# An eigenvalue stage on one core: tiled adjacency load, another order of the squarings' products, and vector products on VectorE

## The chip, the cores and the metric

The kernel runs on one core of a Trainium2 chip. The metric is the device time of one execution in microseconds (us), median of the runs. [...]

## The reference, cut to what matters

The program is a chain of four graph layers over x (16 x 512 x 128) with one 512 x 512 adjacency. Only the first thing that the first layer does matters here: the largest eigenvalue of the adjacency, which scales it ahead of the first product.

```python
    def _L0_gnn_ref(x, L, adjacency, Wc, bc, g1, ...):          # L and adjacency are both adj
        eig = jnp.linalg.eigvalsh(L)
        lam_max = eig[-1] + 1e-08
        L_norm = 2.0 * L / lam_max - jnp.eye(N, dtype=L.dtype)
        xp = jnp.einsum('mn,bnf->bmf', L_norm, x)
        h = xp @ Wc + bc
        ...
    x = _layernorm(x + _L0_gnn_ref(x, adj, adj, ...), axis=-1)
    x = _layernorm(x + _L1_gnn_ref(...)); x = _layernorm(x + _L2_gnn_ref(...)); x = _layernorm(x + _L3_gnn_ref(...))
```

## The kernel before, in words

All five engines run hand-written instruction streams; semaphores alone set the order between them, and each engine works through its own stream in order. Nothing of the later layers can start before `lam_ready` (the eigenvalue), so the stage described here stands alone at the front of the program.

- **Loading.** SP issues one DMA of the whole adjacency into `adjR` (L381; four blocks of 128 rows), then ten small column vectors (L387), eleven token rows of 512 bytes into one partition (L389), x and the weights, and last x again for later layers (`X`, L407). All go through SP's queue in that order.
- **Start.** PE transposes the 16 blocks of 128x128 into banks 0 to 3 (L465, recorded at L458), then waits for all 21 small rows, transposes the column vectors (L467) and spreads the token rows over all partitions with three products from a one-row operand (L469), then spreads the trace (L472). ACT copies the column vectors and the spread rows first (L834, L836) and the transposed adjacency `adjT` after them (L840). DVE takes the trace, adds `adjR` and `adjT` block by block into `Ba` (L1081) and a shift on the diagonal (L1082).
- **Squarings.** `square` runs 13 times (`SQUARINGS`): two in f32 (`FULL`), then ten from fp32r buffers `Ra` and `Rb` and a last one from the same that is written back in f32 to `Bb`. Each is 16 products (m, k): block row m of the result goes to bank m, and product (m, k) reads block k of the source alone. Rows 0 and 1 of the result are finished as the 7th and 8th product, row 2 as the 12th, row 3 as the 16th. ACT copies rows 0 and 2 out of their banks (L846), DVE rows 1 and 3 (L1103), each with a scale that DVE works out from a trace: four diagonal reductions (L1053), a sum (L1095), a product with `ones` on PE that stands after row 2 (L510), and four tiny operations (L1108 to L1113), one squaring ahead. Between the second and third squaring the result is cast to fp32r (L865 on ACT, L1137 on DVE).
- **Weights.** In squarings 2 to 10 PE turns one group of four 128x128 weight blocks at the end (L519, recorded at L458) and ACT copies it out (L854).
- **Vectors.** From the last square `Bb`, DVE sums its rows to `y0` (L1141), PE forms `y0`ᵀ·Bb as one row (L528), ACT copies that row to `yrow` (L870), PE turns it back into a column (L532), DVE copies it to `y0` (L1143), PE forms `y0`ᵀ·adjT (L536), DVE takes two dot products on one partition (L1144 to L1148), PE spreads them (L542), and DVE divides (L1150 to L1157). Four products of the first batch with `adjT` stand around the dot products on PE (L540, L545), four with `lamI` after them (L550). ACT's copy of that sum (L894) opens the first layer proper.

The products of a squaring, and the wait for source blocks, read:

```python
                for k in ks:
                    have((2 * base + k // 2 + 1, 0) if k % 2 == 0 else (0, 2 * base + k // 2 + 1))
                    ins = mm(bank[m][:, :], src[:, k, m * P:(m + 1) * P], src[:, k, :], start=k == 0, stop=k == NT - 1)
                return ins

            part(0, (0, 1, 2))
            part(1, (0, 1, 2))
            part(0, (3,)).then_inc(s["squared"], 1)
            part(1, (3,)).then_inc(s["squared"], 1)
            part(2, range(NT)).then_inc(s["squared"], 1)
```

## Time and profile before

| | us |
|---|---|
| median of 3 runs (lowest to highest) | 1426.05 (1425.17 to 1431.98) |
| the profiled execution | 1427.93 |
| its span, first to last instruction | 1426.2 |
| first product of the first squaring | 18.42 |
| last product of the last squaring ends | 96.15 |
| sum with `lamI` ends, ACT's copy starts | 117.06, 117.08 |

PE is busy for 88% of the span, DVE for 67%, ACT for 63%, POOL for 22%; the chain that ended last is 64% PE, 14% ACT, 13% DVE. These are averages over all layers; the change lies in the first 117 us, so the chain, the order in time and the granted clock of that stretch are what is read. In the rows of the chain, a piece is a start, a length and what ran; "issue" is time in which the engine waited for nothing that the profile shows. An f32 product is recorded as two passes of TensorE, so "x8" in such a row is four products; an fp32r product is one.

### The profile page before, as it was taken

The page shows a single profiled execution, that of the slowest core. Times are in us where ns is not written, and L with a number is a line of the kernel's source. Part 1 is how long each engine was busy: PE and PEld are TensorE (multiplying, and loading weights), DVE is VectorE, ACT ScalarE, POOL GpSimd, SP SyncE. Part 2 cuts the span into 40 slices and gives each one's busy share as a digit, 9 for nine tenths or more (in the row PEclk, how much of TensorE's full clock was granted, in tenths as well). Part 3 has the DMA queues.
Part 4 walks back from the last instruction along what each step waited for, and adds up shares of the span by engine and source line. Part 5 has one row for each costly group of instructions (what it writes and reads, how often), then busy time and mean ns, then how long its engine had stood idle before and what let it go on. Part 6 is the DMA issues. An engine that isn't in the chain of part 4 may idle for free.

```text
span 1426.2 us, 24935 instructions
## 1 busy us (share of the span) xinstructions
PE 1253.1 (88%) x8321; PEld 952.3 (67%) x8321; DVE 950.0 (67%) x2838; ACT 898.7 (63%) x1770; POOL 315.5 (22%) x491
## 2 busy tenths in 40 slices
PE   7986878999999999999998758989998889769997
PEld 3663666666666666766666426787677668339997
DVE  4553567776767777666775536779787779565554
ACT  1330567767776776767777417777877668556663
POOL 0001022221222222122221211000000055525553
PEclk9996899999999999999999889999999989889999
DMA  8002222122222211222210000000000000000111
GB/s 231 19 1 62 60 76 59 50 53 53 60 66 66 55 49 50 52 59 66 59 47 14 1 7 0 1 0 1 1 1 1 1 1 1 1 0 16 31 31 45
DMA packets 47696, 51.63 MB, mean 36 GB/s; under 512 B 9031, under 2 KB 27646, under 8 KB 47614
## 3 DMA queue, kind: packets, MB, share of 16 engines
q1 hardware_dynamic: 46846, 49.54, 13.3%
q10 hardware_dynamic: 768, 1.05, 0.3%
q8 instruction: 45, 0.74, 0.2%
q14 instruction: 37, 0.30, 0.1%
HBM read 12.81 MB, written 4.19 MB: 12 GB/s over the span
## 4 chain that ended last, share of the span: by engine, by line
PE 64%; ACT 14%; DVE 13%; issue 5%; POOL 2%; SPq 1%; DMA 1%; DVEq 0%; ACTq 0%; POOLq 0%
PE bank L458 9%; PE bank L688 8%; PE bank L500 5%; PE bank L594 4%; PE bank L555 4%; ACT arena L945 3%; PE bank L821 3%; PE bank L574 3%; PE bank L711 2%; PE bank L665 2%; PE bank L712 2%; PE bank L713 2%; PE bank L785 2%; PE bank L786 2%; PE bank L784 2%
## 5 line engine op out<-in xcount | busy, mean ns | idle before, releaser
L458 PEld LDWEIGHTS bank<-ident,arena 128*128 128x128 f32 x1488 | 185.6, 146 | 136.3 <-issue 80.9
L458 PE MATMUL bank<-ident,arena 128*128 128x128 f32 x1488 | 232.3, 285 | 49.1 <-POOL arena L1575 9.2
L1237 DVE CUSTOM_DVE_ANT_0 arena<-bank,maskb 128x512 f32<-128x512 f32 x256 | 171.3, 684 | 99.1 <-PE bank L574 98.9
L886 ACT ACTIVATE arena<-arena,negmax 128x512 f32<-128x512 f32 x256 | 183.6, 717 | 56.6 <-DVE negmax L1237 55.7
L574 PE MATMUL bank<-Ks,Qs 128*128 128x512 f32 x256 | 141.3, 553 | 18.8 <-ACT arena L891 13.2
L945 ACT ACTIVATE arena<-bank,lbias 128x512 f32<-128x512 f32 (+1 forms) x252 | 142.2, 652 | 19.4 <-PE bank L723 12.1
L688 PE MATMUL bank<-adjT,arena 128*128 128x512 f32 x256 | 130.6, 610 | 14.5 <-DVE arena L1316 14.5
L711 PE MATMUL bank<-rounded,Qs 128*128 128x512 f32 (+1 forms) x252 | 96.5, 383 | 25.5 <-DVE ag L1326 25.5
L1504 POOL TENSOR_SCALAR vpe<-mv 128x4 f32<-128x4 f32 x64 | 16.9, 264 | 458.1 <-DVE mv L1185 458.1
L891 ACT ACTIVATE arena<-bank 128x512 f32<-128x512 f32 x128 | 76.3, 596 | 31.1 <-PE bank L458 31.1
L712 PE MATMUL bank<-ag,Qs 128*128 128x512 f32 (+1 forms) x252 | 93.3, 370 | 0.0
L713 PE MATMUL bank<-rounded,Qs 128*128 128x512 f32 (+1 forms) x252 | 93.1, 369 | 0.0
L891 ACT ACTIVATE spread<-bank 128x512 f32<-128x512 f32 x112 | 66.5, 594 | 31.2 <-PE bank L458 31.1
L574 PEld LDWEIGHTS bank<-Ks,Qs 128*128 128x128 f32 x256 | 49.7, 194 | 41.3 <-ACT arena L891 17.2
L711 PEld LDWEIGHTS bank<-rounded,Qs 128*128 128x128 f32 x252 | 48.0, 190 | 42.3 <-DVE ag L1326 32.6
L688 PEld LDWEIGHTS bank<-adjT,arena 128*128 128x128 f32 x256 | 46.5, 196 | 37.5 <-issue 18.6
L984 ACT ACTIVATE arena<-arena,negmax,rstd 128x128 f32<-128x128 f32 x128 | 52.7, 482 | 27.2 <-POOL negmax L1569 25.8
L1506 POOL TENSOR_TENSOR rstd<-vpe,halves 128x4 f32<-128x4 f32 x64 | 66.4, 1037 | 5.4 <-POOL vpe L1504 0.2
L952 ACT ACTIVATE arena<-arena 128x512 f32<-128x512 f32 (+1 forms) x72 | 42.9, 604 | 36.1 <-DVE arena L1362 31.9
L1326 DVE TENSOR_TENSOR ag<-H,rounded 128x512 fp32r<-128x512 f32 (+1 forms) x72 | 54.4, 758 | 10.4 <-POOL rounded L1550 5.7
L1181 DVE BATCH_NORM_STATS2 st<-arena 128x6 f32<-128x128 f32 x256 | 55.8, 281 | 7.8 <-POOL arena L1533 6.2
L1192 DVE SCALAR_TENSOR_TENSOR arena<-arena,mv,rowB 128x128 f32<-128x128 f32 x192 | 54.7, 348 | 1.7
(293 smaller groups left out, 3045.3 us busy)
## 6 DMA issues: line engine op xcount, KB each, us to landing
Qs<-q_high SPq DMA_DIRECT2D x128, 64.0 KB, 2.0
Qs<-q_low SPq DMA_DIRECT2D x128, 64.0 KB, 2.0
Ks<-k_high SPq DMA_DIRECT2D x120, 64.0 KB, 2.0
Ks<-k_low SPq DMA_DIRECT2D x120, 64.0 KB, 2.0
arena<-in_x SPq DMA_DIRECT2D x16, 256.0 KB, 2.8
out<-arena SPq DMA_DIRECT2D x16, 256.0 KB, 2.3
arena<-in_adj SPq DMA_DIRECT2D x1, 1024.0 KB, 5.2
Ks<-k_high ACTq DMA_DIRECT2D x8, 64.0 KB, 2.0
```

The costliest lines, as they stand in the source:

```text
L458: ins = tr(dst[:, t * P:(t + 1) * P], src(t), ident[:])
L500: ins = mm(bank[m][:, :], src[:, k, m * P:(m + 1) * P], src[:, k, :], start=k == 0, stop=k == NT - 1)
L574: mm(bank[n % 4][:, :], Qs[p][:, h, t * P:(t + 1) * P], Ks[p][:, h, :], start=True, stop=True) \
L688: ins = mm(bank[GB][:, :], uT[:, t, :], adjT[:, t, :], start=t == 0, stop=t == NT - 1)
L711: mm(o, Wih_high[:, wn, :], x_high[p][n % 2][:, cw], start=True, stop=False)
L712: mm(o, Wih_high[:, wn, :], x_low[p][n % 2][:, cw], start=False, stop=False)
L713: ins = mm(o, Wih_low[:, wn, :], x_high[p][n % 2][:, cw], start=False, stop=t == 0)
L886: go(prob[n % 4], prob[n % 4], ACT.Exp, bias=negmax[p][:, n:n + 1], scale=-1.0, accum_out=sums[p][:, n:n + 1]).then_inc(s["probs_ready"], 1)
L891: go(probT[t % 2][h], bank[n % 4][:, :], ACT.Copy).then_inc(s["probT_by_act"], 1)
L945: go(G[p][n % 2][:, g, 0:nb * w], bank[4 * p + g][:, 0:nb * w], ACT.Tanh if g == 2 else ACT.Sigmoid, bias=lbias[:, (k - 1) * 4 + g:(k - 1) ...
L1237: v.tensor_tensor_reduce(out=prob[n % 4], in0=bank[n % 4][:, :], in1=maskb[:, tasks[n][0], :], scale=1.0, scalar=3.0e38, op0=ALU.add, op1= ...
L1506: g.tensor_tensor(rstd[q][:], vpe[q][:], halves[:, 0:NT], ALU.pow).then_inc(s[done], 1)
```

## The change

The adjacency comes in four DMAs with a semaphore each, and PE transposes a block as it lands. The token rows leave the start: eleven DMAs, issued behind the weights, write them to all partitions of `rowB`. The column vectors are turned and copied after the first squaring; ACT's first work is `adjT`. In a squaring all four rows get their last product (k = 3) as products 13 to 16; the trace's product on PE and the four tiny operations of the next scale stand at the end; the trace is one reduction over a view of the four diagonal blocks. The nine weight groups leave the squarings: six stand behind the first vector product, three behind the dot products. That vector product is `ones`ᵀ·Bb, which gives every partition the column sums; DVE multiplies it with `Bb` and sums (`y1`), PE spreads `y1` with a product against `ident`, DVE does the same with `adjT` (`y2`), and the dot products are of 128x4 columns.

```diff
+        PRODUCTS = [(m, k) for k, m in ((0, 0), (0, 1), (1, 0), (1, 1), (0, 2), (0, 3), (1, 2), (1, 3))] \
+            + [(m, k) for k in (2, 3) for m in range(NT)]
+        BEFORE_DOTS = 6
...
-            sp.dma_start(adjR, a["adj"].rearrange("(t p) m -> p t m", p=P)).then_inc(s["adj_loaded"], 16)
+            for t in range(NT):
+                sp.dma_start(adjR[:, t, :], a["adj"][t * P:(t + 1) * P, :]).then_inc(s[f"adj_loaded{t}"], 16)
...
-            for n, name in enumerate(token_rows):
-                sp.dma_start(rows[0:1, n * D:(n + 1) * D], a[name].rearrange("(o d) -> o d", o=1)).then_inc(s["rows_loaded"], 16)
...
+            for n, name in enumerate(token_rows):
+                sp.dma_start(rowB[:, n, :], a[name].rearrange("(o d) -> o d", o=1).to_broadcast([P, D])).then_inc(s["weights_loaded"], 16)
...
-                part(0, (0, 1, 2))
-                part(1, (0, 1, 2))
...
+                for m, k in PRODUCTS:
...
+                    for row in ((k, m) if k == 0 else (k,)):
+                        have((2 * base + row // 2 + 1, 0) if row % 2 == 0 else (0, 2 * base + row // 2 + 1))
...
+                if n == 0:
+                    pe.wait_ge(s["rows_loaded"], 16 * len(row_names))
+                    tr(bank[5][:, 0:ncol], vecs[0:ncol, :], ident[0:ncol, 0:ncol]).then_inc(s["rows_turned"], 1)
...
             for k in range(NT):
-                ins = mm(bank[6][0:1, :], y0[:, k:k + 1], Bb[:, k, :], start=k == 0, stop=k == NT - 1)
+                have((2 * SQUARINGS + 3 + k // 2, 0) if k % 2 == 0 else (0, 2 * SQUARINGS + 3 + k // 2))
+                ins = mm(bank[7][:, :], ones[:], Bb[:, k, :], start=k == 0, stop=k == NT - 1)
...
+            for w in range(BEFORE_DOTS):
+                turn_weights(w)
             for k in range(NT):
-                ins = mm(bank[7][:, k:k + 1], yrow[0:1, k * P:(k + 1) * P], ones[0:1, 0:1], start=True, stop=True)
...
+                pe.wait_ge(s["vec_ready"], k + 1)
+                ins = mm(bank[2][:, k * P:(k + 1) * P], y1[:, k:k + 1].to_broadcast([P, P]), ident[:], start=True, stop=True)
...
-            mm(bank[3][:, 0:2], ones[0:1, :], small[0:1, 16:18], start=True, stop=True).then_inc(s["vec_done"], 1)
...
+            mm(bank[3][:, 0:2], ones[:], small[:, 16:18], start=True, stop=True).then_inc(s["vec_done"], 1)
+            for w in range(BEFORE_DOTS, 2 * SKIPS + 1):
+                turn_weights(w)
...
-            act.wait_ge(s["vec_done"], 1)
-            go(yrow[0:1, :], bank[6][0:1, :], ACT.Copy).then_inc(s["row_ready"], 1)
+            for w in range(2 * SKIPS + 1):
+                copy_weights(w)
...
-                link(trace(src))
-                v.tensor_reduce(small[:, 4:5], small[:, 0:4], AX.X, ALU.add).then_inc(s["trace_part"], 1)
+                corner = src[:, 0, 0:P]
+                diagonal = bass.AP(corner.tensor, corner.offset, [corner.ap[0], [N + P, NT], [1, P]])
...
-                    if m == 1 and n + 1 < SQUARINGS:
-                        if n >= 1:
-                            dve.wait_ge(s["trace_spread"], n + 1)
-                        r, nr = small[:, 10 + n % 2:11 + n % 2], small[:, 11 - n % 2:12 - n % 2]
...
+                if n + 1 < SQUARINGS:
+                    if n >= 1:
+                        dve.wait_ge(s["trace_spread"], n + 1)
+                    r, nr = small[:, 10 + n % 2:11 + n % 2], small[:, 11 - n % 2:12 - n % 2]
...
+                if n == 2:
+                    dve.wait_ge(s["rows_ready"], 1)
+                    dve.wait_ge(s["weights_loaded"], 16 * N_WEIGHTS)
...
-            v.tensor_reduce(y0, Bb, AX.X, ALU.add).then_inc(s["vec_ready"], 1)
...
+            for k in range(NT):
+                v.tensor_tensor_reduce(out=Ba[:, k, :], in0=Bb[:, k, :], in1=bank[7][:, :], scale=1.0, scalar=0.0, op0=ALU.mult, op1=ALU.add,
+                                       accum_out=y1[:, k:k + 1]).then_inc(s["vec_ready"], 1)
...
+            for k in range(NT):
+                ins = v.tensor_tensor_reduce(out=Ba[:, k, :], in0=adjT[:, k, :], in1=bank[2][:, :], scale=1.0, scalar=0.0, op0=ALU.mult, op1=ALU.add,
+                                             accum_out=y2[:, k:k + 1])
+            link(ins)
+            link(v.tensor_tensor(small[:, 20:24], y1, y2, ALU.mult))
+            v.tensor_reduce(small[:, 16:17], small[:, 20:24], AX.X, ALU.add).then_inc(s["dots_ready"], 1)
```

**Start, PE.** Ahead of the first squaring, before (bank from a source; `arena` holds the adjacency, `H` the column vectors; in brackets the semaphores that the row waits for):

```order
L458 MATMUL bank<-ident,arena 128x128 [waits adj_loaded,ident_ready]
L458 MATMUL bank<-ident,arena 128x128 x15
L467 MATMUL bank<-ident,H 128x44 [waits rows_loaded]
L469 MATMUL bank<-arena,ones 128x512 x2
L469 MATMUL bank<-arena,ones 128x384
L472 MATMUL bank<-small,ones 128x1 [waits trace_part]
L500 MATMUL bank<-arena 128x512 [waits square_act,adjT_ready]
```

and now:

```order
L468 MATMUL bank<-ident,arena 128x128 [waits adj_loaded0,ident_ready]
L468 MATMUL bank<-ident,arena 128x128 x3
...
L468 MATMUL bank<-ident,arena 128x128 [waits adj_loaded3]
L468 MATMUL bank<-ident,arena 128x128 x3
L472 MATMUL bank<-small,ones 128x1 [waits trace_part]
L500 MATMUL bank<-arena 128x512 [waits square_act,adjT_ready]
L500 MATMUL bank<-arena 128x512 [waits square_dve,adjT_ready]
```

The column vectors and the three one-row products are gone from between the transposes and the trace's product, and only the last four transposes wait for the last block.

**One fp32r squaring, PE.** Before (`Qs0` and `Qs1` are `Ra` and `Rb`; `square_act` and `square_dve` count blocks copied by ACT and DVE):

```order
L500 MATMUL bank0<-Qs1 128x512 [waits square_act]
L500 MATMUL bank0<-Qs1 128x512 [waits square_dve]
L500 MATMUL bank0<-Qs1 128x512 [waits square_act]
L500 MATMUL bank1<-Qs1 128x512 x3
L500 MATMUL bank0<-Qs1 128x512 [waits square_dve]
L500 MATMUL bank1<-Qs1 128x512
L500 MATMUL bank2<-Qs1 128x512 x4
L510 MATMUL bank4<-small,ones 128x1 [waits trace_part]
L500 MATMUL bank3<-Qs1 128x512 x4
L458 MATMUL bank6<-ident,H 128x128 x4
```

and now its first six products, its last four and what stands behind them:

```order
L500 MATMUL bank0<-Qs1 128x512 [waits square_act]
L500 MATMUL bank1<-Qs1 128x512 [waits square_dve]
...
L500 MATMUL bank2<-Qs1 128x512 [waits square_act]
L500 MATMUL bank3<-Qs1 128x512 [waits square_dve]
...
L500 MATMUL bank0<-Qs1 128x512
L500 MATMUL bank1<-Qs1 128x512
L500 MATMUL bank2<-Qs1 128x512
L500 MATMUL bank3<-Qs1 128x512
L505 MATMUL bank4<-small,ones 128x1 [waits trace_part]
```

Bank 0 got its last product as the 7th of 16 and gets it now as the 13th; the weight group behind the products is gone.

**From the last squaring to the first layer, PE.** Before (`vec_ready`, `row_ready`, `dots_ready` come from DVE and ACT):

```order
L528 MATMUL bank6<-arena,H 1x512 [waits vec_ready,weights_ready]
L528 MATMUL bank6<-arena,H 1x512 x3
L532 MATMUL bank7<-ones,H 128x1 [waits row_ready]
L532 MATMUL bank7<-ones,H 128x1 x3
L536 MATMUL bank6<-adjT,H 1x512 [waits vec_ready]
L536 MATMUL bank6<-adjT,H 1x512 x3
L540 MATMUL bank4<-adjT,arena 128x512 [waits x_loaded0]
L540 MATMUL bank4<-adjT,arena 128x512
L542 MATMUL bank3<-small,ones 128x2 [waits dots_ready]
L545 MATMUL bank4<-adjT,arena 128x512 x2
L550 MATMUL bank4<-H,arena 128x128 [waits x_loaded0,lam_ready]
```

and now (a weight group is one row that waits and one of three more; of the six groups ahead of the spread the first row and the last group stand here, of the three behind it the last):

```order
L525 MATMUL bank7<-arena,ones 128x512 [waits square_act]
L525 MATMUL bank7<-arena,ones 128x512 [waits square_dve]
...
L460 MATMUL bank5<-ident,H 128x128 [waits rows_ready,weights_loaded]
...
L460 MATMUL bank6<-ident,H 128x128 [waits weights_ready]
L460 MATMUL bank6<-ident,H 128x128 x3
L531 MATMUL bank2<-ident,H 128x128 [waits vec_ready] x4
L535 MATMUL bank4<-adjT,arena 128x512 [waits x_loaded0]
L535 MATMUL bank4<-adjT,arena 128x512 x3
L537 MATMUL bank3<-small,ones 128x2 [waits dots_ready]
...
L460 MATMUL bank5<-ident,H 128x128 [waits weights_ready]
L460 MATMUL bank5<-ident,H 128x128 x3
L544 MATMUL bank4<-H,arena 128x128 [waits x_loaded0,lam_ready]
```

The first vector product waits for blocks of `Bb` one at a time instead of for a column of DVE, weight groups stand in front of the spread of `y1` and behind the dot products, and all four products of the first batch with `adjT` stand ahead of the dot products' spread.

## Rows read from the trace of the kernel before

**Rows 1.** Chain that ended last, start of the program: start us, length us, what.

```profile
0.80 5.17 DMA arena<-in_adj
6.10 3.65 PE bank L458 x16
...
10.01 5.00 PE bank L469 x6
...
17.19 0.70 DVE arena L1081
...
18.42 25.94 PE bank L500 x56
```

**Rows 2.** Order in time, start: start us, us, engine line op out<-in shapes xcount.

```profile
0.80 0.45 SPq L381 DMA_DIRECT2D arena<-in_adj  x1
...
14.93 0.59 PE L472 MATMUL bank<-small,ones 128*128 128x1 f32 x2
...
15.55 0.16 DVE L1078 TENSOR_SCALAR small<-bank 128x1 f32<-128x1 f32 x1 [8.31 <-PE bank L472]
...
16.46 2.10 ACT L840 ACTIVATE adjT<-bank 128x512 f32<-128x512 f32 x4
```

**Rows 3.** DMA issues by line, KB each, median us from issue to landing.

```profile
arena<-in_x SPq DMA_DIRECT2D x16, 256.0 KB, 2.8
```

**Rows 4.** Chain that ended last, fp32r squarings.

```profile
53.27 0.44 PE bank L458 x4
53.71 2.78 PE bank L500 x12
...
57.63 0.44 PE bank L458 x4
...
91.49 4.66 PE bank L500 x20
```

**Rows 5.** ACT's copies and PE's products in the squarings: groups by line, order in time.

```profile
L846 ACT ACTIVATE Qs<-bank,small 128x512 fp32r<-128x512 f32 x20 | 13.8, 689 | 18.6 <-PE bank L500 18.6
...
95.75 0.39 PE L500 MATMUL bank<-Qs 128*128 128x512 f32 x1
```

**Rows 6.** Chain that ended last, at the cast to fp32r.

```profile
44.47 3.56 PE bank L500 x8
...
48.05 0.76 DVE arena L1103
...
49.32 2.81 PE bank L500 x11
```

**Rows 7.** Chain that ended last, from the last squaring to the first layer.

```profile
96.17 0.76 DVE arena L1103
...
97.03 2.30 DVE H L1141
...
99.46 5.30 PE bank L528 x8
...
106.73 5.29 PE bank L536 x8
...
114.24 1.91 PE bank L545 x4
116.15 0.91 PE bank L550 x8
```

**Rows 8.** Order in time: a 512-column multiply-and-reduce on DVE, a weight copy on ACT.

```profile
406.90 0.69 DVE L1237 CUSTOM_DVE_ANT_0 arena<-bank,maskb 128x512 f32<-128x512 f32 x1
...
53.75 0.60 ACT L854 ACTIVATE arena<-bank 128x512 f32<-128x512 f32 x1 [0.89 <-PE bank L458]
```

**Rows 9.** Stretches: us, busy PE, PEld, DVE, ACT, POOL, granted clock, DMA share, GB/s.

```profile
48.00:49.00 1.00, 0.24 (x2) 0.00 (x0) 0.91 (x2) 0.00 (x0) 0.00 (x0) 1.00 0.00 0
...
101.00:102.00 1.00, 1.00 (x2) 0.13 (x1) 0.00 (x0) 0.00 (x0) 0.00 (x0) 0.50 0.00 0
...
104.00:105.00 1.00, 0.75 (x2) 0.00 (x0) 0.00 (x0) 0.21 (x1) 0.00 (x0) 1.00 0.00 0
```

More of the change, by code:

```diff
@@ L462, in _ @@
             pe.wait_ge(s["ident_ready"], 1)
-            pe.wait_ge(s["adj_loaded"], 16)
-            for m in range(NT):
-                turn(bank[m], lambda t: adjR[:, t, m * P:(m + 1) * P]).then_inc(s["adj_turned"], 1)
-            pe.wait_ge(s["rows_loaded"], 16 * N_ROWS)
-            tr(bank[5][:, 0:ncol], vecs[0:ncol, :], ident[0:ncol, 0:ncol])
-            for b, place, first in ((6, slice(0, 512), 0), (7, slice(0, 512), 512), (5, slice(128, 512), 1024)):
-                ins = mm(bank[b][:, place], ones[0:1, :], rows[0:1, first:first + place.stop - place.start], start=True, stop=True)
-            ins.then_inc(s["rows_turned"], 1)
+            for t in range(NT):
+                pe.wait_ge(s[f"adj_loaded{t}"], 16)
+                for m in range(NT):
+                    ins = tr(bank[m][:, t * P:(t + 1) * P], adjR[:, t, m * P:(m + 1) * P], ident[:])
+                    if t == NT - 1:
+                        ins.then_inc(s["adj_turned"], 1)
             pe.wait_ge(s["trace_part"], 1)
@@ L521, in _, with turn_weights @@
+            def turn_weights(w):
+                if w == 0:
+                    pe.wait_ge(s["weights_loaded"], 16 * N_WEIGHTS)
+                    pe.wait_ge(s["rows_ready"], 1)
+                if w >= 2:
+                    pe.wait_ge(s["weights_ready"], w - 1)
+                turn(bank[5 + w % 2], weight_group(w)).then_inc(s["weights_turned"], 1)
             for n in range(SQUARINGS):
                 square(n, ((Ba, Bb) if n < FULL else (Ra, Rb))[n % 2])
-            pe.wait_ge(s["weights_ready"], 2 * SKIPS + 1)
@@ L531, in _ @@
             for k in range(NT):
-                ins = mm(bank[7][:, k:k + 1], yrow[0:1, k * P:(k + 1) * P], ones[0:1, 0:1], start=True, stop=True)
-            ins.then_inc(s["vec_done"], 1)
-            pe.wait_ge(s["vec_ready"], 2)
-            for k in range(NT):
-                ins = mm(bank[6][0:1, :], y0[:, k:k + 1], adjT[:, k, :], start=k == 0, stop=k == NT - 1)
+                pe.wait_ge(s["vec_ready"], k + 1)
+                ins = mm(bank[2][:, k * P:(k + 1) * P], y1[:, k:k + 1].to_broadcast([P, P]), ident[:], start=True, stop=True)
@@ L537, in _ @@
             ins.then_inc(s["vec_done"], 1)
             pe.wait_ge(s["x_loaded0"], 16)
-            for t in (0, 1):
+            for t in range(NT):
                 mm(bank[FRONT][:, :], xT[0][:, t, :], adjT[:, t, :], start=t == 0, stop=False, skip_group_check=True)
             pe.wait_ge(s["dots_ready"], 1)
-            mm(bank[3][:, 0:2], ones[0:1, :], small[0:1, 16:18], start=True, stop=True).then_inc(s["vec_done"], 1)
-            for t in (2, 3):
-                mm(bank[FRONT][:, :], xT[0][:, t, :], adjT[:, t, :], start=False, stop=False, skip_group_check=True)
+            mm(bank[3][:, 0:2], ones[:], small[:, 16:18], start=True, stop=True).then_inc(s["vec_done"], 1)
@@ L830, in c1 @@
                 return cols[:, col[name] + k:col[name] + k + 1]
-            act.wait_ge(s["rows_turned"], 1)
-            go(cols[:], bank[5][:, 0:ncol], ACT.Copy)
-            for b, place, first in ((6, slice(0, 512), 0), (7, slice(0, 512), 4), (5, slice(128, 512), 8)):
-                ins = go(rowB[:, first:first + (place.stop - place.start) // D, :].rearrange("p a d -> p (a d)"), bank[b][:, place], ACT.Copy)
-            ins.then_inc(s["rows_ready"], 1)
-            act.wait_ge(s["adj_turned"], NT)
             for m in range(NT):
+                act.wait_ge(s["adj_turned"], m + 1)
                 go(adjT[:, m, :], bank[m][:, :], ACT.Copy).then_inc(s["adjT_ready"], 1)
@@ L861, in _ @@
                 square(n, Bb if n == SQUARINGS - 1 else ((Bb, Ba) if n < FULL else (Rb, Ra))[n % 2])
+                if n == 0:
+                    act.wait_ge(s["rows_turned"], 1)
+                    go(cols[:], bank[5][:, 0:ncol], ACT.Copy).then_inc(s["rows_ready"], 1)
                 if n == FULL - 1:
@@ L1048, in _, with trace @@
             v = nc.vector
-            def trace(src, wait=None):
+            def trace(src):
                 for t in range(NT):
+                    dve.wait_ge(s[f"adj_loaded{t}"], 16)
                     ins = v.tensor_tensor_reduce(out=junk[:, t * P:(t + 1) * P], in0=src[:, t, t * P:(t + 1) * P], in1=ident[:], scale=1.0,
```

77 lines of the change are left out of this document (27 added, 50 removed).

## The prediction

> **What bounds the kernel now.** I read the chain of waits in order of time first, then the order in time of the same stretch, then groups by line for durations, then the granted clock. Nothing of the four layers starts before the eigenvalue, so the first 117 us stand on the chain whole, and what they lose or gain moves everything behind them: the later layers wait for this stage or for each other. The only transfer that could hold them on its own clock, the second copy of x, is first read by GpSimd deep in the first layer.
>
> The chain has three parts. At the start the adjacency lands at 5.97, PE transposes it until 9.75, and then the path runs through the small rows: PE multiplies one-row operands until 15.01, ACT copies those, and only then the adjacency; the first squaring starts at 18.42 [rows 1, 2]. In the fp32r squarings PE never waits: a squaring with its weight group takes 4.36 from one group to the next (53.27 to 57.63), of which 0.44 is the group [rows 4]. Behind the last squaring, from 96.15, the path goes from engine to engine with one long step each: a sum on DVE of 2.30, and two products with a one-column operand of 5.30 and 5.29 [rows 7]. During the first of them the granted clock is 0.50, the 1.2 GHz level, after 3.3 us in which PE stood idle (96.15 to 99.46); it is back at 1.00 by 104 [rows 7, 9].
>
> **Start.** SP now issues four DMAs where it issued one. An issue takes 0.45 [rows 2], with the gap 0.5, so the last leaves SP 1.5 later. The bytes are the same. Lower bound for the last block's landing: 2.3 (its issue) plus the 2.8 that 256 KB of x take from issue to landing [rows 3], 5.1. Upper bound: the present 5.97 plus 1.5, so 7.5. I take 5.9, near the single transfer, since the same megabyte has to come through the same queue. From there: four transposes at 3.65/16 = 0.23 each, 0.9 [rows 1]; the trace's product, 0.62 until DVE starts on it (14.93 to 15.55 [rows 2]); one tiny operation with its handover 0.2; from DVE's addition to the first product 18.42 - 17.19 = 1.23 [rows 1]; handovers 0.25. That makes 9.1. ACT's first copy of `adjT` is no later than the trace: a copy is 2.10/4 = 0.53 [rows 2] and it starts after one transpose, not four. Gain 18.4 - 9.1 = **9.3**, bounds 7.7 and 10.1. What is moved off: the token rows cost eleven issues behind the weights instead of eleven in front, and are first needed after the squarings; turning the column vectors is a 44-column product after the first squaring, 0.1.
>
> The first two squarings are 56 passes in 25.94 up to the next product of another line [rows 1]; at the 0.445 of a later pass (3.56/8 [rows 6]) they would take 24.9, so at least 1.0 went to a slow start. PE will come to the first squaring from a few transposes and some 2 us of idling instead of from 8.9 us of work. I allow a loss of **0.7** for a longer slow start; bounds are a gain of 1.0 (none at all) and a loss of 2.0.
>
> **Squarings.** What waits is now the turn from one squaring to the next: bank 0 gets its last product as the 13th. Product 13 starts 12 x 0.23 = 2.76 after the first (4.66/20 = 0.23 [rows 4]), lasts 0.39, ACT's copy takes 0.69 [rows 5], handovers 0.07: the next squaring can start at 3.91. Its second product needs DVE's copy of bank 1, one product later and 0.76 long [rows 7], which adds about 0.05. So 3.95, against 16 x 0.23 = 3.7 of pure products: PE waits about 0.25, and the trace's product falls into that gap. The third and fourth copies start behind the first on the same engine, and the fifth product needs them only a microsecond into the squaring, by when they are done. Gain 4.36 - 3.95 = 0.41 in each of the eight squarings between two weight groups, 3.3; the last two had no group and gain nothing. Bounds for the period: 3.7 (no wait seen) and 4.25 (each copy 0.3 later, about half a copy); so from 5.3 down to 0.3 in all.
>
> At the cast something is lost. Now PE idles from 48.03 to 49.32 there, for DVE's copy and cast [rows 6]; two products of the next squaring are ready earlier. With the change DVE runs four tiny operations of about 0.2 between the copy and the cast, and the second product already needs the cast block, so 14 products stand behind it instead of 11: I add 0.4. Squarings together **+2.9**. DVE's own work in a squaring (two copies, the 512-column reduction at 0.69 [rows 8], four tiny operations) is some 3 us of 3.95, so it doesn't become the bound; its new wait for the weights has them landed long before.
>
> **Vectors**, counted from the end of the last product, E = 96.15. The first block of `Bb` is copied at about E, so `ones` x Bb starts there and takes 8 passes of 0.43, with drain until E + 3.65. DVE then does four multiply-and-reduce of 0.69 [rows 8], until E + 6.5. PE turns six weight groups meanwhile: 0.44 each [rows 4], but two banks and ACT's copy of 0.60 [rows 8] set the pace, about 0.63 a group, so the sixth ends at E + 7.05, half a microsecond after `y1`. Spread of `y1`: 8 passes of 0.91/8 [rows 7], at DVE by E + 8.1. Four reductions more, 2.76, and two tiny ones: E + 11.3. PE's four products with `adjT` take 3.4 to 3.8 (two take 1.91 [rows 7]) and end at E + 11.4 to 11.8, a tie. From there on the present rows hold: 2.8 from the dot products' spread to the end of the `lamI` products (114.24 to 117.06 [rows 7]); in place of two products with `adjT` there stand three weight groups, 1.7 with ACT's copy between. That ends at E + 14.3, where now it is E + 20.9. Gain **6.6**; half a microsecond more if the groups don't hold up the spread, 3.4 less if the clock falls (below).
>
> **Sum** against the profiled execution of 1427.93 (span 1426.2, and 1.7 around it): 9.3 - 0.7 + 2.9 + 6.6 = 18.1, so 1409.8. The median of the runs is 1.9 below that execution; from 1426.05 it is **1408.0**.
>
> **Rivals.** *Half clock at the vectors.* Between `ones` x Bb and the spread PE does nothing but transposes and short waits for 3.5 us. For: the present trace fell to 0.50 in this very place when PE stood idle [rows 9]. Against: PE isn't idle, six groups of 0.44 fill three quarters of the time. If the products with `adjT` run at 1.2 GHz, their 8 passes take 0.43 more each, +3.4: 1411.4; one such stretch as short as the one at 101 to 103 [rows 9] costs half of that. The Trainium skill ("TensorE: Matmul & The Clock Gate", Part 4: PE-mode transpose) says that the full clock doesn't engage for transposes, by which this rival would be the forecast. No row of the present trace shows transposes alone for that long, so I keep it second.
>
> *The blocks land one after another.* If 256 KB transfers didn't overlap, four times 2.8 would put the last at 12.0, 6.1 later: 1414.1. Against: the single transfer already moves a megabyte in 5.17 [rows 1].
>
> *The squarings lose the clock*, the case that ends slower. PE idles in every squaring now, and does so in eleven of them in a row. At half clock a squaring's products take 3.7 more. Five of eleven at half clock take the gain back, seven (26 - 18) make it slower by more than 0.5%; all eleven give 1408 + 41 = 1449. Against: PE idled for over a microsecond at the cast with the clock at 1.00 [rows 6, 9], and here it is a quarter of one in four. The Trainium skill (the same page, Part 1: "A second HAM failure mode: psum-queue depth-cycling") tells of a kernel that paid for such short gaps between groups of products; the gap at 48 speaks against it here.
>
> *The gain doesn't arrive*: small losses in all three parts at their bounds (start 7.7 - 2.0, squarings 0.3, vectors 3.2) leave 9.2, so 1416.9. To come within 0.5%, 7.1, it would need still another loss behind the stage.
>
> **How the numbers follow.** Forecast 0.53; half clock at the vectors 0.30; late blocks 0.05; losses at several bounds together, or one behind the stage, 0.08, half of it within 0.5%; squarings at half clock 0.04. Faster 0.92, same 0.04, slower 0.04; 0.5% is about what a measurement of this kernel can tell from none. The range must hold the forecast with its bounds and the second case: 1403 (start, squarings and vectors each near their better end) to 1413.5.
>
> **What would show it.** Right: the first product of the first squaring near 9.1 in the changed trace; 3.9 to 4.0 between first products of successive fp32r squarings, with a gap of about 0.25 that ends with ACT's copy of bank 0; some 14.3 from the end of the last product to ACT's first copy for the first layer. Wrong: a first product later than 10.5, a granted clock of 0.50 among the squarings, or weight copies on ACT as the last thing that the `lamI` products wait for by more than a few tenths.

## The result and the profile after

The changed kernel took 1415.41 us (median of 6 runs, 1412.54 to 1418.36), the kernel before beside it 1426.57 (6 runs, 1423.56 to 1431.98): a ratio of 0.9917, with the interval 0.9894 to 0.9939. It is faster, by more than the 0.5% that can be told apart, but 7.4 above the forecast and 1.9 outside the range. Two later sets of the same kernel gave 1410.45 (0.989 [0.9867, 0.9913]) and 1411.62 (0.9896 [0.987, 0.9923]), inside it, so part of the miss belongs to the first set alone. In the rows, PE is TensorE, PEld its weight loads, DVE VectorE, ACT ScalarE, POOL GpSimd and SP SyncE.

The profiled execution of the first set took 1418.36. The page of the profile shows its span, and the busy time of each engine:

```profile
span 1416.6 us, 24844 instructions
PE 1249.2 (88%) x8307; PEld 953.9 (67%) x8307; DVE 943.2 (67%) x2774; ACT 895.3 (63%) x1766; POOL 315.9 (22%) x491
```

What the change touches ends with ACT's first copy for the first layer, the mark that I use throughout. It stands at 102.93 here and at 117.08 in the kernel before (the products that release it end at 117.06 [rows 7]): 14.15 of the forecast 18.1 are there, and behind the mark the span runs 1313.7 instead of 1309.1, which takes 4.6 back. The chain that ended last, start (start us, length us, what):

```profile
1.72 4.19 DMA arena<-in_adj
5.95 1.97 PE bank L468 x8
7.91 0.23 PE bank L472 x2
...
9.59 16.91 PE bank L500 x32
26.69 13.95 PE bank L500 x32
```

The one-row products of [rows 1] are gone from it and the first squaring starts at 9.59 instead of 18.42. But the first squaring's 32 passes take 16.91, the second's 13.95. TensorE's start in order of time (start us, us, engine line operation, shapes, count, idle time before and what ended it):

```profile
3.69 1.94 PE L468 MATMUL bank<-ident,arena 128*128 128x128 f32 x8 [3.69 <-DMA arena<-in_adj]
5.95 1.97 PE L468 MATMUL bank<-ident,arena 128*128 128x128 f32 x8 [0.31 <-DMA arena<-in_adj]
...
9.59 7.90 PE L500 MATMUL bank<-arena 128*128 128x512 f32 x11 [1.45 <-DVE arena L1071]
```

The eight transposes of 5.95 are those of the third and the fourth block. DVE, which reads a block's diagonal as it lands, waits for the fourth until 6.50:

```profile
6.50 0.29 DVE L1043 CUSTOM_DVE_ANT_0 H<-arena,ident 128x128 f32<-128x128 f32 x1 [0.28 <-DMA arena<-in_adj]
```

Eleven passes take 7.90 here, a mean of 0.72, against the 0.445 that the prediction read from [rows 6]: the first seven start 0.86 apart (9.59 to 15.60), the later ones 0.43. The two squarings last 31.05, from 9.59 to 40.64, where the kernel before took 29.6.

The same chain at the cast and in the fp32r squarings:

```profile
42.45 3.72 PE bank L500 x15
...
50.90 4.03 PE bank L500 x16
...
55.08 4.01 PE bank L500 x16
...
59.23 4.03 PE bank L500 x16
```

This answers to [rows 4, 6]. A squaring takes 4.15 (55.08 to 59.23) where the forecast had 3.95 and the kernel before 4.36. One turn from a squaring to the next, in order of time:

```profile
55.08 0.81 PE L500 MATMUL bank<-Qs 128*128 128x512 f32 x2
...
58.49 1.26 ACT L835 ACTIVATE Qs<-bank,small 128x512 fp32r<-128x512 f32 x2 [2.89 <-PE bank L500]
58.73 1.41 DVE L1095 TENSOR_SCALAR Qs<-bank,small 128x512 fp32r<-128x512 f32 x2 [1.45 <-PE bank L500]
58.92 0.28 PE L505 MATMUL bank<-small,ones 128*128 128x1 f32 x2
59.23 1.27 PE L500 MATMUL bank<-Qs 128*128 128x512 f32 x4
```

PE waits, as foreseen, for ACT's copy of bank 0, which starts at 58.49 and lasts 0.69. What the prediction did not have is in the first row: the first two products of the squaring last 0.81 together where two in the middle are 0.23 apart.

From the last squaring to the first layer, the chain again, to be held against [rows 7]:

```profile
88.40 3.70 PE bank L525 x8
92.10 0.45 PE bank L460 x4
...
95.72 0.89 PE bank L531 x8
96.61 3.44 PE bank L535 x8
...
100.69 0.61 ACT plain L843
...
101.34 0.66 PE bank L460 x4
102.00 0.91 PE bank L544 x8
...
102.93 0.70 ACT arena L883
```

The last product ends at 88.26, ACT's copy starts at 102.93: 14.7, where the kernel before takes 20.9. The granted clock (the value behind the five engines' busy times; 1.00 is the 2.4 GHz level, 0.50 the 1.2 GHz level) of the squarings and of this stretch:

```profile
60.00:70.00 10.00, 9.93 (x45) 7.97 (x44) 6.56 (x23) 2.53 (x4) 0.00 (x0) 1.00 0.00 0
...
88.00:96.00 8.00, 7.39 (x38) 4.57 (x37) 4.15 (x12) 3.84 (x8) 0.00 (x0) 1.00 0.00 1
96.00:102.00 6.00, 5.75 (x30) 3.58 (x29) 4.46 (x20) 1.44 (x3) 0.40 (x1) 1.00 0.01 1
```

It is 1.00 in all of them, and in 52 to 60, 70 to 80 and 80 to 88 as well; [rows 9] had 0.50 here. In the kernel before the second one-column product ran at half clock too (0.50 in 108 to 110), which the prediction did not read. Such a product takes 3.59 at full pace (`start_only`, below), so by an estimate from these rows some 3.4 of the 6.25 gained are half clock that is no longer paid.

### The profile page after: what moved, and what is told of

The parts are those of the page before. It is cut to its first block, busy times and chain, and to the rows that moved or that the text cites. A ratio compares the mean times of both kernels' runs of the same rounds, so it can differ in the third digit from the quotient of the medians.

```text
span 1416.6 us, 24844 instructions
## 1 busy us (share of the span) xinstructions
PE 1249.2 (88%) x8307; PEld 953.9 (67%) x8307; DVE 943.2 (67%) x2774; ACT 895.3 (63%) x1766; POOL 315.9 (22%) x491
## 4 chain that ended last, share of the span: by engine, by line
PE 64%; ACT 14%; DVE 13%; issue 5%; POOL 2%; SPq 1%; DMA 0%; DVEq 0%; ACTq 0%; POOLq 0%
PE bank L460 9%; PE bank L682 8%; PE bank L500 5%; PE bank L588 4%; PE bank L549 4%; ACT arena L934 3%; PE bank L815 3%; PE bank L568 3%; PE bank L705 2%; PE bank L707 2%; PE bank L706 2%; PE bank L659 2%; PE bank L779 2%; PE bank L780 2%; PE bank L778 2%
## 5 line engine op out<-in xcount | busy, mean ns | idle before, releaser
L460 PEld LDWEIGHTS bank<-ident,arena 128*128 128x128 f32 x1472 | 181.8, 145 | 131.1 <-issue 74.8
L460 PE MATMUL bank<-ident,arena 128*128 128x128 f32 x1472 | 228.4, 283 | 43.8 <-POOL arena L1574 9.8
L705 PE MATMUL bank<-rounded,Qs 128*128 128x512 f32 (+1 forms) x252 | 97.8, 388 | 25.5 <-DVE ag L1325 25.5
L707 PE MATMUL bank<-rounded,Qs 128*128 128x512 f32 (+1 forms) x252 | 94.7, 376 | 0.0
L706 PE MATMUL bank<-ag,Qs 128*128 128x512 f32 (+1 forms) x252 | 94.5, 375 | 0.0
```

The lines of the kernel that those rows point to most:

```text
L460: ins = tr(dst[:, t * P:(t + 1) * P], src(t), ident[:])
L705: mm(o, Wih_high[:, wn, :], x_high[p][n % 2][:, cw], start=True, stop=False)
L706: mm(o, Wih_high[:, wn, :], x_low[p][n % 2][:, cw], start=False, stop=False)
L707: ins = mm(o, Wih_low[:, wn, :], x_high[p][n % 2][:, cw], start=False, stop=t == 0)
```

## The experiments

Three things had to be told apart: whether the 4.6 behind the mark are the changed kernel's own or chance; whether the order of the products gains or loses; and what the slow start costs.

**The changed kernel again**, no edit, twice: `after_again` and, in a later set, `after_third`.

> The changed kernel once more, for what lies behind the stage: from ACT's first copy of the first layer to the end it took 1313.7 us in the first profile of the changed kernel and 1309.1 in that of the kernel before, with the same instructions. Theory (chance): the difference is half-clock stretches that fall elsewhere in each execution, so this profile gives anything from 1306 to 1316, and the median of the runs stays at 1413 to 1417. Rival (the changed stage slows the later layers): again 1313 to 1315, in every kernel with the changed stage.

> The changed kernel a third time, in another session, because its medians so far differ by 5 us (1415.4 and 1410.45) while those of the kernel before agree (1426.6, 1426.2). Theory (where half-clock stretches fall, at the first squaring and in the layers behind, is settled by the execution, not by the kernel): a median between 1409 and 1416, the first squaring at full pace from a time that lies anywhere from 6.9 to 15.5, and the time behind ACT's first copy between 1308 and 1316 and the longer, the more half-clock time it has (123 us of it in the short ones so far, 133 to 137 in the long ones). Rival (one of the two sessions was disturbed): a median within 1 us of one of them and a profile like it.

Measured: 1410.45 (6 runs; before 1426.17) and 1411.62 (6 runs; before 1426.47); the first was expected at 1413 to 1417 and came out lower. In the traces the mark stands at 99.50 and 99.86, and 1308.4 and 1309.0 follow, as in the kernel before. The instructions behind the mark are the same in number and kind, so the 4.6 of the first profile are not a fixed cost of the change. A part of them shows in the granted clock there, in the first profile of the changed kernel

```profile
906.00:909.00 3.00, 2.36 (x8) 2.36 (x9) 2.94 (x7) 2.76 (x7) 0.00 (x0) 0.56 0.00 0
1063.00:1066.00 3.00, 2.76 (x10) 2.76 (x11) 2.93 (x7) 2.85 (x7) 0.00 (x0) 0.57 0.00 0
```

and at the same times in `after_again`:

```profile
906.00:909.00 3.00, 3.00 (x22) 3.00 (x21) 2.90 (x6) 2.17 (x6) 0.00 (x0) 1.00 0.00 0
1063.00:1066.00 3.00, 3.00 (x21) 3.00 (x20) 2.70 (x7) 2.69 (x6) 0.00 (x0) 1.00 0.00 0
```

Two stretches near the 1.2 GHz level that the other profile does not have. Followed against the kernel before, instruction by instruction on ACT, the lead of the first profile is 13.7 at 900 and 12.3 at 910, then 12.4 at 1060 and 10.9 at 1066: it loses 1.4 and 1.5 across them, 2.9 of the 4.6. For the rest, the lead rises to 16.2 by 190 and falls to 13.9 between 780 and 830; what does that was not followed further. The other thing that differs is the start, in `after_again`:

```profile
3.68 1.94 PE L468 MATMUL bank<-ident,arena 128*128 128x128 f32 x8 [3.68 <-DMA arena<-in_adj]
5.87 1.56 PE L468 MATMUL bank<-ident,arena 128*128 128x128 f32 x8 [0.25 <-DMA arena<-in_adj]
...
9.07 8.52 PE L500 MATMUL bank<-arena 128*128 128x512 f32 x19 [1.52 <-DVE arena L1071]
```

The second eight transposes are already faster, and 19 passes take 8.52, 0.45 each: full pace from the first product. The two squarings last 28.2 instead of 31.05.

**The kernel before again**, no edit: `before_again`, and later `before_2`, `before_3`, `before_4`, one execution each.

> The kernel before once more, one look. Theory: behind ACT's first copy of the first layer 1308 to 1316 us, as for every kernel of this study. Rival (the kernel before has shorter later layers than kernels with the changed stage): 1309 again. Either way 4.36 a squaring and 20.9 or, where a half-clock stretch among the vectors falls away, 19.2 from the last product to that copy.

> The kernel before, unchanged, one look. The question is where 1.4 to 3.6 us of the gain in the stage stay: taken from the medians, the time behind ACT's first copy for the first layer is 1307.8 for the kernel before and 1309.2 to 1311.4 for eight kernels with the tiled start. If the stage before is sometimes shorter than the traces so far show, ACT's copy stands 1 to 3 us earlier than 117.1 to 117.4 here or in the next two looks. If the layers behind are shorter in the kernel before, the time behind is 1306 to 1308.5 here and in the next two looks. If neither, 1309 to 1313 behind a copy at 117.1 to 117.4, and the difference lies in the spread of single runs.

> The kernel before, unchanged, a second look; expectations as for the first.

> The kernel before, unchanged, a third look; expectations as for the first.

Measured: 1431.89, 1431.98, 1430.9 and 1429.82. Behind the mark stand 1312.8, 1312.8, 1312.4 and 1313.0, all more than in the profile on which the prediction rests. So no trace shows shorter layers in the kernel before; they take 1309 to 1313 there. The mark stands at 117.42, 117.48 and 116.81, but at 115.13 in `before_4`. Its chain at the start shows why:

```profile
6.34 3.64 PE bank L458 x16
...
10.17 2.57 PE bank L469 x6
...
16.14 8.24 PE bank L500 x14
```

The one-row products that take 5.00 in [rows 1] take 2.57: here they run at full pace, after transposes that took as long as ever. The first squaring then starts at 16.14, 2.3 earlier, though at half pace again (the granted clock of 16.2 to 20 is 0.50). The stage before is itself of two lengths, by the clock of its start.

**The old order of the products** in the changed kernel, `old_order`:

```diff
-PRODUCTS = [(m, k) for k, m in ((0, 0), (0, 1), (1, 0), (1, 1), (0, 2), (0, 3), (1, 2), (1, 3))] \
-    + [(m, k) for k in (2, 3) for m in range(NT)]
+PRODUCTS = [(0, 0), (0, 1), (0, 2), (1, 0), (1, 1), (1, 2), (0, 3), (1, 3)] + [(m, k) for m in (2, 3) for k in range(NT)]
```

> The changed kernel with the products of each squaring in the order of before (row 0 finished as the 7th product, row 1 as the 8th, row 2 as the 12th, row 3 as the 16th); weight groups, trace and vectors as changed. Theory: the turn between squarings costs 0.40 us of 4.155 (ACT's copy of bank 0 on the path, and two products whose weights can't be loaded ahead); with the old order the period falls to 3.63 + 0.12 = 3.75, eleven turns, so 4 us less from the first to the last squaring than in the changed kernel: about 1411.4. Rival (the copies or the trace's product set the period whatever the order): 4.1 again, 1415.4.

Measured: the mark at 95.76, 3.7 before that of `after_again`, and a median of 1408.88 (0.9873 [0.9849, 0.9896]), 1.6 less than `after_again` of the same set, where 4 was expected; the two intervals overlap, so that the medians don't decide, and the mark does. The traced execution had 1315.8 behind the mark, the longest of all. The chain of its squarings:

```profile
46.81 3.75 PE bank L499 x16
50.56 0.12 PE bank L504 x2
50.68 3.75 PE bank L499 x16
```

PE is busy from end to end, 3.87 for a squaring: sixteen products and the trace's; the changed kernel takes 4.13 to 4.18 in all five traces that have its order. So the new order costs 0.29 in each, and what the squarings gain in the changed kernel comes from the weight groups moved off, 0.49 each, against that loss.

**The start alone**, `start_only`: the kernel before with tiled loads, token rows by broadcast DMAs, ACT's copies of `adjT` first and the column vectors behind the first squaring; products and vectors as before.

```diff
-            sp.dma_start(adjR, a["adj"].rearrange("(t p) m -> p t m", p=P)).then_inc(s["adj_loaded"], 16)
+            for t in range(NT):
+                sp.dma_start(adjR[:, t, :], a["adj"][t * P:(t + 1) * P, :]).then_inc(s[f"adj_loaded{t}"], 16)
...
+                if n == 0:
+                    pe.wait_ge(s["rows_loaded"], 16 * len(row_names))
+                    tr(bank[5][:, 0:ncol], vecs[0:ncol, :], ident[0:ncol, 0:ncol]).then_inc(s["rows_turned"], 1)
```

> The kernel before with the change's start alone: adjacency in four loads, token rows by broadcast behind the weights, adjacency copied first on ACT, column vectors turned after the first squaring. Squarings, weight groups and vector products as before. Theory: first product at 9.6 instead of 18.42, 8.8 earlier, of which a longer slow start takes back 0 to 1.7, then a squaring period of 4.36 and 20.9 for the vectors as before: about 1418.5 to 1419.5. Rival (the start's gain is lost behind it): 1423 or more.

Measured: 1419.01 (0.9946 [0.9923, 0.9968]), the first product at 9.43, the mark at 106.49. Beside the 1426.17 of its set that is 7.2 of the change's 15.7. Its vectors take 19.24 instead of 20.93, by the pace of the second one-column product alone (5.29 in [rows 7]), the first is as slow as before. So the median came out as expected partly by luck: the mark gained 10.6, of which these 1.7 were not asked for, and 3.4 of it did not reach the median. The rows of the two products:

```profile
90.57 5.30 PE bank L529 x8
...
97.83 3.59 PE bank L537 x8
```

**A busy TensorE ahead of the first squaring**, `warm`: products of ones with ones where PE has nothing to do.

```diff
+            def keep_busy(n):
+                for _ in range(n):
+                    mm(bank[7][:, 0:P], ones[:], ones[:], start=True, stop=True)
+
             pe.wait_ge(s["ident_ready"], 1)
+            keep_busy(5)
             for t in range(NT):
                 pe.wait_ge(s[f"adj_loaded{t}"], 16)
...
             mm(bank[4][:, 0:1], ones[:], small[:, 4:5], start=True, stop=True).then_inc(s["trace_spread"], 1)
+            keep_busy(3)
```

> The changed kernel with products of ones by ones into an unused bank on PE: five ahead of the first block's transposes, three between the trace's product and the first squaring; their results are not used. The changed kernel's first squaring ran at half pace from 9.59 to 15.51, which costs 3.0 us. Theory (PE's idling ahead of the squaring is what leaves the clock low): full pace at or soon after the first product, 2 to 3 us less, about 1413. Rival (the transposes between 3.7 and 7.9 don't raise the clock, so that eight small products change nothing): half pace until 13 to 16 again, 1415.4 as before.

Measured: 1410.83 (0.9889 [0.9866, 0.9912]), level with `after_again`. Full pace holds from 5.07, the first product starts at 8.55 and the mark stands at 98.89. But `after_again` had reached full pace at 6.88 by itself, so the medians tell nothing of what the extra products are worth. In the three traces that have them, full pace comes at 5.02 to 6.05; in the five with the same start and none of them, at 6.88, 7.07, 7.90, 12.27 and 15.51. Against the first profile of the changed kernel, the last of these, the first two squarings are 2.8 shorter in this trace (8.55 to 36.79).

**The better parts together**, `best`: `old_order` and `warm`, and DVE's cast to fp32r ahead of its four tiny operations; `best_late` also turns one weight group fewer ahead of the spread and moves the last four behind the first layer's first product with `Wc`.

```diff
+                if n == FULL - 1:
+                    dve.wait_ge(s["square_dve"], 2 * FULL + 2)
+                    for m in (1, 3):
+                        v.tensor_copy(Ra[:, m, :], Ba[:, m, :]).then_inc(s["square_dve"], 1)
                 if n + 1 < SQUARINGS:
                     if n >= 1:
                         dve.wait_ge(s["trace_spread"], n + 1)
...
-        BEFORE_DOTS = 6
+        BEFORE_DOTS = 5
```

> The changed kernel with three edits: products in the order of before, DVE's cast ahead of the next scale's four tiny operations in the second squaring, and the small products of ones ahead of the first squaring. Theory: 3.87 a squaring as with the old order alone, 0.6 less at the cast (second product of the third squaring 0.9 instead of 1.8 after the f32 squarings end), first product near 8.6 at full pace; ACT's first copy of the first layer near 94.5, and a median 4.5 us below the changed kernel in the same session. Rival (gains in this stage no longer arrive, because the half-clock stretches behind give them back): the same median as the changed kernel within 1.5.

> The same as best, and four of the nine weight groups moved behind the first layer's first product with Wc, where PE idles for six microseconds; five stay behind the first vector product. Theory: the spread of y1 starts as soon as y1 is there and the lamI products wait for DVE alone: 13.2 instead of 14.3 from the last squaring to ACT's first copy, 1 us less than best. Rival (DVE's two rounds of reductions set that time already): 14.2 again, and the same median as best.

Measured: `best` 1406.6 (0.9864 [0.9834, 0.9893]), 5.0 under `after_third` of its set, mark at 94.99; `best_late` 1405.58 (0.986 [0.9831, 0.9889]), mark at 94.35. Both beat both kernels: nine of their ten executions lie below every one of `after_third`. Between the two the medians, 1.0 apart, do not decide. `best` was expected 4.5 under the changed kernel, with the mark near 94.5. The cast in `best`:

```profile
37.87 0.44 DVE Qs L1105
...
38.35 3.71 PE bank L506 x15
```

From the end of the f32 products to the awaited second product it is 1.3 (0.9 was expected), where the changed kernel takes 1.8 (40.64 to 42.45) and `old_order`, which has the products in the same order and the cast in the old place, 1.8 too. The vectors in `best_late`:

```profile
80.74 3.44 PE bank L531 x8
...
87.30 0.89 PE bank L537 x8
...
94.35 0.70 ACT arena L890
```

The spread starts 6.56 behind the last product, 7.46 in the changed kernel (88.26 to 95.72), and the stretch is 13.6, between the 13.2 expected and the 14.26 of `best`.

**The place of the layers in time**, `delay`: `warm` with no products ahead of the load and 62 behind the trace's.

> The changed kernel with 62 products of ones with ones behind the trace's product, whose result isn't used, so that ACT's first copy for the first layer stands at 116 to 118, as in the kernel before, with everything after it as in the changed kernel. If the place in time at which the layers start decides how many half-clock stretches they meet, the time behind comes back to 1307.5 by the medians: median 1425.5 to 1427. If it is the changed kernel's own (its weights on ACT, its token rows, what lies where in memory), it stays at 1309.2 to 1311.4: median 1427.5 to 1430.

Measured: 1423.25 (12 runs; 0.9979 [0.9967, 0.9992]); the 62 products took 13.95, less than planned, so the mark stands at 111.17, not at 116 to 118. 1310.2 follow it, and with the 1.7 around the span the median puts 1310.4 there. Moving the layers by 11.7 against `after_again` did not shorten them. The median lies below both ranges because the mark fell short; for the last 6 us of the way to 117 the question stays open.

## Why the prediction was right and wrong

**Where the 7.4 lie.** In the traced execution of the first set 3.95 of the forecast gain are missing ahead of the mark: 0.5 at the start, 0.7 in the first two squarings, 2.4 in the fp32r squarings and 0.35 in the vectors. Another 4.6 are lost behind the mark, where the prediction put nothing: it took the layers over as they stood in one trace. The median lies 2.95 under that execution, 1.1 more than the 1.9 that was taken over, which gives so much back. So two steps failed, the fp32r squarings in every trace, and the constant time behind the stage in the first set.

**Start: right in size, with the landing too early.** The first product came at 9.59, 9.07 and 9.52 in three profiles; 9.1 was said. But the last block landed at 6.5 in all three, not at 5.9, and its four transposes stood behind those of the third block, so that in the first profile they began at 6.86. What gave most of this back is shorter than it was put: 0.46 from the trace's product to DVE where 0.62 stood, and nothing of the 0.25 for handovers. In `after_again` the transposes ran at full pace from 6.88 on, which saved another 0.5; that 9.07 meets 9.1 is luck.

**The loss of the slow start: wrong size, and not one size.** Said: 0.7 lost. The two squarings took 31.05 in the first profile, so 1.4 lost, and 28.2 in `after_again`, so 1.4 gained, just outside the bound of 1.0. The reason behind the term was wrong: that a few transposes would leave TensorE slower than 8.9 us of work did. In the kernel before that work was itself at half pace [rows 1], as `before_4` with 2.57 for it shows, and the transposes alone did bring full pace, in the changed kernel by 6.88 and 7.9 in two profiles out of three, and by 7.07 in `old_order`. When it comes differs from trace to trace. In the one trace of the first set it came at 15.5; that set's median is 5.0 above that of `after_again`, and of these the start and what it does to the mark, 102.93 against 99.50, is 3.4 in the two traces.

**Squarings: the step that failed.** Said: +2.9, by a period of 3.95. Measured: 47.6 from the end of the f32 squarings to the last product, 48.1 before, so +0.5. The mechanism was right, a wait of PE for ACT's copy of bank 0, and so was the copy's 0.69. Mis-sized was the way to product 13: the prediction counted 12 x 0.23 = 2.76 from products in the middle of a squaring, but the 13th starts 2.93 after the first (58.01 against 55.08), because the third starts 0.65 after it, not 0.46. Product 13 to the start of ACT's copy takes 0.48 where 0.39 and a part of the handovers stood. 2.93 + 0.48 + 0.69 + 0.05 = 4.15. The rows of DVE's copies, of the weight loads (PEld) and of the third and the 13th product show where the 0.65 come from:

```profile
54.58 1.41 DVE L1095 TENSOR_SCALAR Qs<-bank,small 128x512 fp32r<-128x512 f32 x2 [1.47 <-PE bank L500]
...
55.07 0.19 PEld L500 LDWEIGHTS bank<-Qs 128*128 128x128 f32 x1
55.38 0.19 PEld L500 LDWEIGHTS bank<-Qs 128*128 128x128 f32 x1
...
55.73 0.86 PE L500 MATMUL bank<-Qs 128*128 128x512 f32 x3
...
58.01 0.62 PE L500 MATMUL bank<-Qs 128*128 128x512 f32 x2
```

DVE's copy of bank 1 lasts 0.75, until 55.33. The weights of the second product load right behind it, at 55.38, and the product starts at 55.42, 0.34 after the first; the prediction gave this wait 0.05 on top of 0.23. The third follows 0.31 later. In the middle of a squaring a load begins 0.23 ahead of its product (55.73 to 55.96), and products start 0.23 apart; the loads of these two begin 0.01 and 0.04 ahead. In the old order, where nothing is waited for, only the first load of a squaring is that late (58.24, its product 58.27), and the third product starts 0.55 after the first (58.27 to 58.82), as in the kernel before (53.47 to 54.02). So half of the difference is there without a wait and could have been read before. That a late load holds up the next product fits all three traces; no run changes the loads alone, so it is not shown by itself. The shortfall of 2.4 by parts: the seven squarings with a weight group from 50.9 on gain 0.2 each instead of 0.41, 1.35 instead of 2.9 (29.17 for seven, 30.52 before); the last two, which had no group and were to come out even, lose 0.6 together (8.19 for both, 7.56 before, so that 3.95 each would have lost 0.3 already); the first two lose 0.2 where the cast was to cost what they gained. The prediction's own bound for the period, 4.25, held the value, but the sum took the better half of it. The row against it was there: [rows 4] give 3.92 without a group, the last two took 3.78, so at 4.15 the order loses in every squaring what it was to save, and `old_order` shows the 0.29.

**Vectors: right.** Said 14.3 behind the last product, measured 14.67 to 14.68 in three traces; a gain of 6.25 for 6.6. The six groups held the spread as expected, though longer: the last sum of `y1` ends at 94.80 and the spread starts at 95.72, 0.9 for the half microsecond that was put; `best_late`, with groups moved, takes 13.61 where `best` takes 14.26. One of the signs of being wrong was touched: `lam` is there at 101.51, and the `lamI` products start at 102.00, behind a weight group that had waited for ACT's copy until 101.30. That is half a microsecond, at the edge of the few tenths allowed.

**From profile to median: a step that looked safe.** The 1.9 by which the kernel before's profiled execution stood over its median were taken over to the changed one. The other profiles of the kernel before stood 3.6 to 5.7 above the median of their sets, the nine profiles of kernels with the tiled start between 2.3 below and 4.4 above. The profiled execution of `after_again` took 1409.64, against 1409.8 forecast for a profiled one. That agreement is luck: its fp32r squarings gained 0.6 instead of 2.9, and its first two squarings gained 1.4 instead of losing 0.7. Its median is 2.4 above the forecast all the same.

**Rivals.** *Half clock at the vectors* (0.30): didn't happen, 1.00 throughout. The row that the prediction missed here is its own: [rows 1] have 3.65 us of transposes alone, followed by products at half pace. The Trainium skill ("TensorE: Matmul & The Clock Gate", Part 4: PE-mode transpose) says that the full clock doesn't engage for transposes. The traces agree in part: of eleven with nothing but transposes ahead, full clock came at 6.63 to 9.93 in five, while the transposes ran or as they ended, and at 12.27 to 22.36 in six. They are recorded as one MATMUL row each, where an f32 product has two; no row names the mode in which they run. *Late blocks*: not as priced; the last block landed 0.6 later than said, not 6.1. *Squarings lose the clock*, the slower side: no; eleven in a row, each with PE waiting for a copy, at 1.00. What the Trainium skill tells of a kernel that paid for such short gaps (the same page, Part 1: "A second HAM failure mode: psum-queue depth-cycling") isn't borne out here. *The gain doesn't arrive*, at 1416.9, is the one that the first set comes nearest to, but in the number alone. Its recipe was 9.2 gained in the stage, with every part at its bound; the trace has 14.15, with the squarings near their bound (0.5 for 0.3), the start short of it (7.4 for 5.7) and the vectors nearly whole (6.25 for 3.2). The rest went behind the stage, a loss that was named there and priced together with the others at 0.08, while what lies behind the stage differs by 8 from one profile to another.

**What stays open.** Median less mark and 1.7 gives 1307.8 behind the mark for the kernel before, and 1309.2 to 1311.4 for the nine others, while the traces give 1309.1 to 1313.0 and 1307.6 to 1315.8. So 1.4 to 3.6 of the gain in the stage don't reach the median. If most executions of the kernel before start as `before_4` does, with the mark at 115.1, that is 2.0 of it; one profile in five showed this, and which is the common one is not settled. Neither is what decides when full pace comes at the start, nor why the first set is slower: five of its six executions lie above every one of the changed kernel's two later sets, so more differs between the sets than a draw for each execution. The later sets ran on chips 4, 9 and 12, that of the first set is not on record, and chip and chance were not told apart.

## What to carry to other kernels

Where a product waits for a freshly copied operand, time its first pass from a place where such a wait already stands, not from the middle of a run of products, and set the period that results against the same loop without the wait: here the order opened a turn of 0.29 in a loop in which nothing had waited. Look at the start of several profiles before a term is built on its clock. And where the layers behind a change vary by 8 us, a stage is judged by marks in the trace, and a forecast of the whole needs a range that holds that spread.

## What of the hardware was not expected

- Transposes alone brought TensorE to full pace in some traces: eight took 1.94 from 3.68 on, the next eight 1.56, and the squaring behind them ran at 0.45 a pass (`after_again`). In the first profile of the changed kernel the same sixteen took 1.94 and 1.97, and the squaring behind them began at 0.86 a pass.
- What lies behind the mark took 1307.6 to 1315.8 in fourteen profiles. The three longest, 1313.0, 1313.7 and 1315.8, have the most time at the lower clock there, 131.3, 131.3 and 134.7 us; the other eleven have 114.1 to 127.9. A straight line through the fourteen rises by 0.34 us for each microsecond at the lower clock; which of the two causes the other, it doesn't say. The two stretches that could be followed, 3.4 us each, cost about 1.5 each.
- In the first profile of the changed kernel the granted clock reads 1.00 in 9.6 to 15.4, where the passes start 0.86 apart, twice the 0.43 of full pace: before the first change of level in the records, the pace of like products is the better witness.
- Two products that wait for their operands last 0.81 together and start 0.34 apart, the third 0.31 later; once the run is under way, starts are 0.23 apart.
